# Attention scores in two halves: strips 2 and 3 half an image behind strips 0 and 1

## What was changed

The four banks become two pairs. In `step_a(n)` strips 0 and 1 compute scores of image n+1 while strips 2 and 3 compute transposed scores of image n-1; in `step_b(n)` strips 0 and 1 compute transposed scores of image n while strips 2 and 3 compute scores of image n+1. Maxima and exponentials are taken in two instructions for each image, one for each pair of banks, and the diagonal tile of the maxima (`mdiag`) has two buffers. The small jobs between the steps on all three engines are placed anew: the latent projection is split in its two parts around `step_b`, and token transposes move between the two projections of queries and keys.

```diff
-            def exponentials(n):
-                act.wait_ge(st_ps, n + 1)
+            def exponentials(n, a):
+                act.wait_ge(st_ps, 2 * n + a + 1)
                 after(act, pv_ps, n)
-                act.activation(probs[:, :, :], banks(), ACT.Exp).then_inc(exp_done, 1)
+                act.activation(probs[:, 2 * a:2 * a + 2, :], pair(a), ACT.Exp).then_inc(exp_done, 1)
 
...
             for n in range(1, NI):
+                exponentials(n - 1, 1)
+                if n % 2 == 0:
+                    p = (n + 4) // 2
+                    if p < G:
+                        high_x(p)
+                    p = (n + 2) // 2
+                    if p < G:
+                        keys_out(p)
...
+                weighted_out(n - 1)
                 if n == 10:
                     inhibition_exp(0)
-                weighted_out(n - 1)
...
+                exponentials(n, 0)
+                if n == NI - 1:
+                    exponentials(n, 1)
...
-            def maximum(n):
+            def maximum(n, a):
                 after(dve, m_ps, n)
-                dve.wait_ge(s_ps, n + 1)
-                dve.tensor_reduce(by_strip(mx[:, :])[:, :, 0:NB], banks().rearrange("p b (j k) -> p b j k", j=NB),
-                                  AX.X, ALU.max).then_inc(max_done, 1)
+                dve.wait_ge(s_ps, 2 * n + a + 1)
+                dve.tensor_reduce(by_strip(mx[:, :])[:, 2 * a:2 * a + 2, 0:NB],
+                                  pair(a).rearrange("p b (j k) -> p b j k", j=NB), AX.X, ALU.max).then_inc(max_done, 1)
 
             def maxima_out(n):
                 dve.wait_ge(m_ps, n + 1)
-                after(dve, st_ps, n)
-                dve.tensor_tensor(mdiag[:, :, :], trans[:, 0:T].unsqueeze(1).to_broadcast([128, NB, T]),
+                after(dve, st_ps, 2 * n - 2)
+                dve.tensor_tensor(mdiag[n % 2][:, :, :], trans[:, 0:T].unsqueeze(1).to_broadcast([128, NB, T]),
                                   column[:, 2 * PT + 2:2 * PT + 6].unsqueeze(2).to_broadcast([128, NB, T]),
                                   ALU.mult).then_inc(mdiag_ready, 1)
 
...
+                    maximum(n + 1, 0)
...
+                if n + 1 < NI:
+                    maximum(n + 1, 1)
+                divide(n - 1)
+                if n % 2 == 1:
+                    p = (n + 3) // 2
+                    if p < G:
+                        low_latents(p)
+                    if n == 13:
+                        x2_low(2)
+                if n + 1 < NI:
+                    maxima_out(n + 1)
+                if n == 7:
...
+            def strips(a):
+                return (2 * a, 2 * a + 1)
+
+            def keys_wait(n):
+                if n % 2 == 0:
+                    pe.wait_ge(keys_ready, n + 2)
+                    pe.wait_ge(queries_ready, n // 2 + 1)
+
+            def block_masks(a):
+                for i in strips(a):
+                    pe.matmul(bank(i)[0:T, 0:TC], later[strip(i), :], keys[strip(i), :].unsqueeze(1).to_broadcast([STRIP, NB, T]),
+                              start=True, stop=False, skip_group_check=True)
+
+            def maxima_and_masks(n, a):
+                for i in strips(a):
+                    pe.matmul(bank(i)[0:T, 0:TC], keys[strip(i), :], mdiag[n % 2][strip(i), :, :].rearrange("p j t -> p (j t)"),
+                              start=True, stop=False, skip_group_check=True)
+
+            def triangles(masks):
 
                 for a in range(BLOCKS):
                     w = min(STRIP, T - STRIP * a)
                     for i in range(NB):
+                        if masks[i // 2] is None:
+                            continue
                         pe.matmul(bank(i)[0:T, 0:TC].rearrange("p (j k) -> p j k", j=NB)[:, :, STRIP * a:STRIP * a + w],
                                   unit[strip(i), (BLOCKS - 1 - a) * STRIP:(BLOCKS - 1 - a) * STRIP + T],
+                                  masks[i // 2][strip(i), 0:w].unsqueeze(1).to_broadcast([STRIP, NB, w]),
                                   start=False, stop=False, skip_group_check=True)
 
+            def two_heads(n, a, t):
+
+                for i in strips(a):
+                    last = pe.matmul(bank(i)[0:T, 2 * t * T:2 * (t + 1) * T].rearrange("p (a k) -> p a k", a=2),
+                                     queries_of(n, i, t), keys_of(n, i, t), start=False, stop=(t == 1), skip_group_check=True)
+                if t == 1:
+                    last.then_inc(s_ps, 1)
+
+            def one_head(n, a, j):
+
+                for i in strips(a):
+                    last = pe.matmul(bank(i)[0:T, j * T:(j + 1) * T], keys_of(n, i, j // 2)[:, j % 2, :],
+                                     queries_of(n, i, j // 2), start=False, stop=(j == NB - 1), skip_group_check=True)
+                if j == NB - 1:
+                    last.then_inc(st_ps, 1)
+
+            def first_scores():
+
+                keys_wait(0)
+                pe.wait_ge(unit_set, 1 + 3 * NB)
+                for a in range(2):
+                    block_masks(a)
+                triangles((causal, causal))
+                for t in range(2):
+                    for a in range(2):
+                        two_heads(0, a, t)
+
+            def step_a(n):
+
+                if n + 1 < NI:
+                    keys_wait(n + 1)
+                    if n == 0:
+                        pe.wait_ge(max_done, 1)
+                    else:
+                        pe.wait_ge(exp_done, 2 * n - 1)
+                    block_masks(0)
+                if n > 0:
+                    pe.wait_ge(mdiag_ready, n)
+                    pe.wait_ge(max_done, 2 * n + 2)
+                    maxima_and_masks(n - 1, 1)
+                triangles((causal if n + 1 < NI else None, causal_t if n > 0 else None))
+                for j in range(NB):
+                    if j % 2 == 0 and n + 1 < NI:
+                        two_heads(n + 1, 0, j // 2)
+                    if n > 0:
+                        one_head(n - 1, 1, j)
+
+            def step_b(n):
+
+                pe.wait_ge(mdiag_ready, n + 1)
+                if n + 1 < NI:
+                    pe.wait_ge(max_done, 2 * n + 3)
+                else:
+                    pe.wait_ge(exp_done, 2 * n - 1)
+                maxima_and_masks(n, 0)
                 if n == 0:
+                    pe.wait_ge(max_done, 2)
                 else:
+                    pe.wait_ge(exp_done, 2 * n)
+                if n + 1 < NI:
+                    block_masks(1)
+                    triangles((causal_t, causal))
+                else:
+                    maxima_and_masks(n, 1)
+                    triangles((causal_t, causal_t))
+                for j in range(NB):
+                    one_head(n, 0, j)
+                    if n + 1 == NI:
+                        one_head(n, 1, j)
+                    elif j % 2 == 0:
+                        two_heads(n + 1, 1, j // 2)
 
...
             def weighted(n):
 
                 b, m = (n // 2) % 2, n % 2
-                pe.wait_ge(exp_done, n + 1)
+                pe.wait_ge(exp_done, 2 * n + 2)
...
+            first_scores()
             tokens_transposed(1)
-            embed(5, MOST)
+            embed(5, range(0, 3))
+            step_a(0)
             maxima_transposed(0)
-            scores(1)
             latents(1)
             project_v(0)
-            transposed_scores(0)
-            maxima_transposed(1)
+            step_b(0)
             project_qk(1, 0)
             project_qk(1, 1)
+            maxima_transposed(1)
+            embed(5, range(3, PT))
             tokens_transposed(2)
-            embed(5, REST)
             for n in range(1, NI):
-                if n + 1 < NI:
-                    scores(n + 1)
-                if n == 1:
-                    pe.wait_ge(z_ready, NTILE)
-                weighted(n - 1)
+                step_a(n)
                 if n % 2 == 1:
                     p = (n + 3) // 2
                     if p < G:
-                        latents(p)
-                    if n == 9:
-                        route(0)
+                        latents(p, (0,))
                 else:
+                    if n == 10:
+                        logits_back(0)
                     p = (n + 2) // 2
                     if p < G:
                         project_qk(p, 0)
+                    if p + 1 < G:
+                        tokens_transposed(p + 1)
+                    if p < G:
                         project_qk(p, 1)
-                    if n == 8:
-                        x2_transposed(1)
-                transposed_scores(n)
-                if n + 1 < NI:
-                    maxima_transposed(n + 1)
-                weighted_transposed(n - 1)
-                if n % 2 == 1:
-                    p = (n + 1) // 2
-                    if p < G:
-                        project_v(p)
-                    if n in (7, 13):
-                        x2_transposed(0 if n == 7 else 2)
-                    if n == 9:
```

(202 more changed lines are left out.)

96 lines of the change are left out of this document (8 added, 88 removed).

## What the kernel has to compute

```python
h = tok(x)                                   # patches -> layernorm -> W_proj -> layernorm, class token, positions
h = concatenate([h, txt], axis=1)            # 16 images x 114 tokens x 256
xn = layernorm(h)
c_kv = xn @ W_dkv.T                          # latents, 128
q = xn @ W_dq.T @ W_uq.T                     # 16 heads of 16
q_lat = einsum('bqhd,hdl->bhql', q, k_eff)
attn = softmax(causal(einsum('bhql,bkl->bhqk', q_lat, c_kv) / 4))
h = h + einsum('bhql,hld->bqhd', attn @ c_kv, v_eff)
h = h + ffn(layernorm(h))                    # 8 experts, all evaluated, weighted by a router
```

## The kernel as it stood

| | |
|---|---|
| median of 3 runs | 425.21 us (424.88 to 425.48) |
| the profiled execution | 425.33 us, span 423.6 us |
| PE busy | 392.6 us, 93% |
| PEld busy | 341.1 us, 81% |
| DVE busy | 243.8 us, 58% |
| ACT busy | 185.7 us, 44% |
| POOL busy | 153.6 us, 36% |
| mean granted TensorE clock | 0.993 |

### Its profile

The page is one execution under the profiler, slowest core; times in us unless marked ns, Lnnn a source line. Parts: engine busy times, 40 slices in busy tenths (PEclk is TensorE's granted clock), DMA queues, the critical chain, the costliest instruction groups (busy, mean ns, idle before and its releaser), DMA issues.

```text
span 423.6 us, 9195 instructions
## 1 busy us (share of the span) xinstructions
PE 392.6 (93%) x3677; PEld 341.1 (81%) x3677; DVE 243.8 (58%) x534; ACT 185.7 (44%) x311; POOL 153.6 (36%) x220
## 2 busy tenths in 40 slices
PE   3988998999998779989999999999999999999993
PEld 2876777777787667979999899989999999999982
DVE  4788777777767783445873255663434434444352
ACT  5334436757756545458533364232323223222230
POOL 3272214465254313655632142333323333233330
PEclk9999999999999999989999999999999999999998
DMA  7740000020221122133002112012221101122001
GB/s 204 227 148 24 13 3 23 7 77 3 76 77 34 46 76 49 44 96 99 23 22 47 24 43 68 24 23 49 37 66 31 44 24 43 25 66 46 22 1 44
DMA packets 14210, 22.21 MB, mean 52 GB/s; under 512 B 1887, under 2 KB 12331, under 8 KB 14040
## 3 DMA queue, kind: packets, MB, share of 16 engines
q1 hardware_dynamic: 14168, 21.63, 18.7%
HBM read 19.09 MB, written 1.93 MB: 50 GB/s over the span
## 4 chain that ended last, share of the span: by engine, by line
PE 72%; DVE 10%; ACT 6%; issue 3%; POOL 3%; DMA 2%; SPq 1%; POOLq 0%; DVEq 0%; ACTq 0%
PE ring L89 12%; PE ring L90 11%; PE ring L91 11%; PE proj_a L89 4%; PE proj_a L90 4%; PE proj_a L91 4%; ACT probs L764 4%; PE trans L89 3%; PE trans L91 3%; PE trans L90 3%; PE ring L1555 3%; PE psY L1568 2%; DMA praw<-in_patches 2%; DVE mx L1075 2%; PE ring L1525 2%
## 5 line engine op out<-in xcount | busy, mean ns | idle before, releaser
L657 POOL TENSOR_TENSOR hf<-sg,wu 128x456 f32<-128x456 f32 x64 | 74.6, 1171 | 147.4 <-DVE wu L1297 107.2
L89 PE MATMUL ring<-x2h,expert_w_hi 128*128 128x456 f32 x252 | 93.1, 369 | 0.0
L90 PE MATMUL ring<-x2h,expert_w_lo 128*128 128x456 f32 x252 | 92.8, 368 | 0.0
L91 PE MATMUL ring<-x2l,expert_w_hi 128*128 128x456 f32 x252 | 92.3, 366 | 0.0
L1297 DVE TENSOR_TENSOR wu<-ring,wb 128x456 f32<-128x456 f32 x63 | 39.4, 631 | 83.8 <-PE ring L91 77.3
L880 ACT ACTIVATE sg<-ring 128x456 f32<-128x456 f32 x63 | 34.6, 551 | 108.6 <-PE ring L91 108.6
L1304 DVE TENSOR_TENSOR hl<-hf,hh 128x456 fp32r<-128x456 f32 x64 | 53.4, 839 | 28.1 <-ACT hh L887 26.0
L887 ACT CAST hh<-hf 128x456 fp32r<-128x456 f32 x64 | 36.2, 572 | 37.5 <-POOL hf L657 37.3
L89 PEld LDWEIGHTS ring<-x2h,expert_w_hi 128*128 128x128 f32 x252 | 47.3, 188 | 4.8
L91 PEld LDWEIGHTS ring<-x2l,expert_w_hi 128*128 128x128 f32 x252 | 47.3, 188 | 4.8
L90 PEld LDWEIGHTS ring<-x2h,expert_w_lo 128*128 128x128 f32 x252 | 47.3, 188 | 4.4
(11 more groups left out here) (255 smaller groups left out, 700.9 us busy)
## 6 DMA issues: line engine op xcount, KB each, us to landing
wb<-routing_rows SPq DMA_DIRECT2D x32, 228.0 KB, 3.1
stage<-in_expert_weights SPq DMA_DIRECT2D x8, 768.0 KB, 4.3
out_tokens<-res SPq DMA_DIRECT2D x8, 228.0 KB
praw<-in_patches SPq DMA_DIRECT2D x5, 324.0 KB
h<-in_txt SPq DMA_DIRECT2D x2, 616.0 KB
raw<-in_attn_weights SPq DMA_DIRECT2D x1, 1024.0 KB, 13.3
wproj<-in_W_proj SPq DMA_DIRECT2D x1, 768.0 KB, 6.8
h<-emb SPq DMA_DIRECT2D x16, 36.0 KB
```

The source lines that it names most:

```text
L89: pe.matmul(out, whi, xhi, start=first, stop=False)
L90: pe.matmul(out, wlo, xhi, start=False, stop=False)
L91: return pe.matmul(out, whi, xlo, start=False, stop=last)
L657: pool.tensor_tensor(hf[m][:, :], sg[m][:, :], wu[m][:, :], ALU.mult).then_inc(hf_ready, 1)
```

## Expected

The prediction took a closed loop over the four score banks to bound the attention stage. Saving 5.2 us over 13 steady images and about 1 us at the stage's end gave 419.0 us, range 415.3 to 423.3.

## On the chip

New time over old: 1.0072, so slower.

The changed kernel takes 428.75 us (median of 14 runs, 425.53 to 432.35) beside 425.59 us for the kernel before: a ratio of 1.0072, 95% interval 1.0042 to 1.0102, so it is slower by 0.7%, about 3.1 us. The ratio leaves out the slowest of these runs, 432.35 us, which fell in a slower state. The profiled execution shown here took 431.56 us, with a span of 429.8 us and a mean granted TensorE clock of 0.981; the profiled execution of before had 0.993. It is one of the slowest of the 14, so what follows shows the loss larger than the median run has it.

The account below looks back on a forecast made before the run.

Parts of the forecast that it names:

- The loop and the halves: Attention stage: four score banks form a closed 7.35 us loop; halved readers take 0.9 to 1.0 and 1.05 us.
- The experts: After the attention stage: the experts stay as they are.
- The size of the gain: Steady attention images: a mean turn of 6.9 instead of 7.3 us, 0.4 us for each of 13, 5.2 us.
- The end of the stage: End of attention, where fillers run out: should return about 1 of its 4.8 idle us.
- The other side: Attention: VectorE reaches half maxima late behind its reordered queue, 0.3 us more per image, about 429 us; chance of slower 0.09.

## Review

### Why the prediction was wrong

**The outcome.** 419.0 us was forecast, in a range of 415.3 to 423.3; it came to 428.75, slower. The main cause: in the new order VectorE's router arithmetic stands directly in front of a half maximum and runs beside GpSimd's weight split. Two short instructions took 1.27 and 1.21 us instead of 0.17 and 0.19, TensorE waited 2.06 us, and its clock then fell to 1.2 GHz. In the profiled run it fell twice more before the experts, behind waits for exponentials of 1.59 and 1.04 us; an estimate is 1.3 to 1.7 us for each stretch. With zeros written instead of GpSimd's subtraction for two experts, the wait of 2.06 us was 0.25, two of the three stretches were gone, and the changed kernel went from 1.0072 to 1.0027 of the kernel before (the two intervals overlap a little); the same edit to the kernel before gained nothing (1.0015, 0.999 to 1.004). With the router's arithmetic left out of both, the change is at 0.9949, without any of the three stretches, and the order before at 0.9968.

**The loop and the halves: right.** The step that said one turn of the four banks was a closed loop in which full-size readers were exposed was borne out: steps stayed at 1.5 us, the half maximum and the half set of exponentials took 1.11 and 0.93 us, and turns in which neither came late took 6.62 us (odd images) and about 7.4 us (even ones), where 6.6 and 7.2 were forecast. The experts were said to stay as they are, and did: from image 15 to the end of the span it is 259.1 us in both profiles.

**The size of the gain: too large.** 0.4 us for each of 13 images, 5.2 us, was taken. Measured were 2.86 us over ten images, 0.29 each. Pairs of turns without a late half gave about 0.3 for each image (7.0 against 7.3); the even turns came out longer than estimated, and in the turn from image 4 to 5 (8.32 us, 7.25 before) a half maximum waited behind VectorE's layernorm statistics of later images, again stretched beside GpSimd: two instructions of four columns took 0.89 and 1.19 us instead of 0.17 each.

**The end of the stage: wrong in sign, and the step that failed.** It was said to give back about 1 us of its 4.8 idle us. Instead image 10 to image 15 took 40.69 us, where it had been 33.50. The step treated the reordered queues of VectorE and ScalarE as if their instructions kept their lengths and the clock stayed at 1.00. The first could have been doubted from the trace of the kernel before, in which the same router instruction takes 0.19 us in one turn and 1.26 us in the next, beside GpSimd's split of 145.42 to 149.16 us:

```profile
141.51 0.19 DVE L1155 TENSOR_TENSOR rt<-rt,rs 114x32 f32<-114x32 f32 x1
...
147.95 1.26 DVE L1155 TENSOR_TENSOR rt<-rt,rs 114x32 f32<-114x32 f32 x1
```

The clock could not: before, TensorE waited up to 1.4 us for a maximum in this stage and stayed at 1.00. How exposed a half reader is could be worked out from the prediction's own figures, too: a half step gives a reader about 1.1 us of work and a wait of about 1.2 us, so any 2 us in front of it are exposed at once, while the maximum before had 2.46 us of TensorE work (0.93 and 1.53) to hide behind.

**The other side was named, with its price.** The prediction's way to the slower side was VectorE reaching the half maxima late behind its reordered queue, at about 429 us. That is what happened in kind, although in a few places and with the clock's part in it rather than 0.3 us on every image. That 428.75 us lies so close to 429 is luck: ten turns gained, and the last five lost far more than 0.3 us each. Its chance of 0.09 was small for a risk that the trace of the kernel before already showed.

**What stays open.** Without any router work the last five images still take 33.80 us in the new order and 32.44 in the old one. A wait of 1.6 us for the second exponentials of image 12, which stand behind a weight split of 1.48 us on ScalarE, is left there, where no projection fills it; the turn from image 12 to 13 makes up the difference (8.61 us beside 7.19). Moving ScalarE's weight split behind these exponentials made new waits (431.54 us), so what the new order could reach there was not settled. The difference of the two orders without the router, 0.9949 to 0.9968, is also smaller than the two intervals. And why the waits of 1.59 and 1.04 us were followed by the lower clock with the router's work in place, and not without it, is not shown.

**The clock's share varies.** Over 14 runs of the changed kernel the mean granted clock and the time go together: the two at 0.992 and 0.993 took 425.53 and 426.39 us, the three at 0.981 took 430.52 to 431.56. The order is not strict (one run at 0.989 took 430.95 us). These two runs suggest that with little clock loss the change is about even with the kernel before, the 2.9 us gained in ten turns being spent on the late waits. That the clock alone makes the rest is not shown: with matmuls put into four of the late waits two stretches went, but the median stayed at 429.03 us.

### What to carry to other kernels

Cutting a reader in two and overlapping the halves shortened a loop that alternates writers and readers, by 0.3 us a turn here, but it also doubled the meeting points and shortened the slack at each: list, for each half, what stands in front of it on its engine's queue, above all work of another stage that comes only in a few iterations. Short chains on VectorE should be looked at together with what GpSimd runs beside them, because moving either by 2 us can make two 0.2 us instructions into 2.5 us. An average gain for each turn is worth little if a few turns fall out of step and TensorE's clock goes with them.

### What the runs showed of the hardware

Some VectorE instructions of 32 columns or fewer took as long as a whole GpSimd instruction beside them: 1.27 and 1.21 us with a GpSimd subtraction of two SBUF tensors in pieces of 1.25 us (3.75 us for three), 0.48 and 0.19 us with a GpSimd memset in its place. Not all did: a reduction of the router's tile to four columns kept 0.17 us inside such a subtraction, right ahead of two instructions of 1.20 us. The Trainium skill, page "SBUF — State Buffer", section "Who interferes with whom", says that a VectorE instruction with two SBUF inputs contends with a GpSimd instruction that reads SBUF and not with one that only writes, and that the second to issue fully blocks; this case agrees, with 1.21 us against 0.19 us for the instruction with two inputs. The same section counts one-input `tensor_scalar` in its two-port modes among the contenders. Here such an instruction took 1.27 us beside the subtraction, 0.48 us beside the memset (1.48 us for its three pieces) and 0.17 us in the kernel before, which fits; in which mode it ran, no run shows.

A wait of one size did not always bring the lower clock. The wait of 1.6 us before the weighted sums of image 12 was followed by a clock of 0.63 in the changed kernel, 14 us after an earlier stretch; with the router left out, and with zeros for GpSimd, the same wait of 1.6 us was followed by 1.00. A wait of 1.0 us before the weighted sums of image 14 was followed by 0.58 in the changed kernel and by 0.57 with zeros for GpSimd, and by 1.00 with the router left out.
